# Last batch of an audio tower: bias sum in three blocks, halves added by a matrix product, result added from PSUM

## What was changed

A third matrix of constants is loaded, of 128x128: row p holds 0.5 in the two columns of channel p mod 64. GpSimd doubles it to ones (`spread`). The last batch's bias sum is split into three instructions, one for each block. Each block is multiplied with `spread` instead of transposed with the identity: the product has the frames on partitions, the halves added and each channel twice. VectorE adds each product straight from PSUM to both parities of `r` in one instruction. The other batches are as before, and so is the order of the two stores.

```diff
+            sp.dma_start(half2, consts[:, P:2 * P]).then_inc(half_in, 16)      # behind interp2, ahead of fc1_rows
...
+            pool.wait_ge(half_in, 16)
+            pool.tensor_tensor(spread, half2, half2, ALU.add).then_inc(spread_ok, 1)
...
+        d_last_ps = bank03[:, 0:NB, 0:C]
+            def spread_last():
+                pe.wait_ge(spread_ok, 1)
+                for j in range(NB):
+                    pe.wait_ge(u_ok, B + j)
+                    nc.tensor.matmul(d_last_ps[:, j, :], u_sb[1][:, P * j:P * j + P], spread, start=True, stop=True)\
+                      .then_inc(d_last, 1)
...
             project(7, 1)
-            transpose_change(7, 1)
+            spread_last()
...
-                nc.vector.scalar_tensor_tensor(u_sb[u][:, 0:NPE], u_ps[:, u, 0:NPE], fc2_bias[:, :],
-                                               ll_t[:, b, :].bitcast(FP32), ALU.add, ALU.subtract)\
-                  .then_inc(u_ok, 1)
+                for cols in ((slice(0, NPE),) if b < B - 1 else [slice(P * j, min(P * j + P, NPE)) for j in range(NB)]):
+                    nc.vector.scalar_tensor_tensor(u_sb[u][:, cols], u_ps[:, u, cols], fc2_bias[:, :],
+                                                   ll_t[:, b, cols].bitcast(FP32), ALU.add, ALU.subtract)\
+                      .then_inc(u_ok, 1)
...
+            def finish_last():
+                dve.wait_ge(r_ok, B + 1)
+                for j in range(NB):
+                    dve.wait_ge(d_last, j + 1)
+                    rv = r[:, B - 1, j, :, :]
+                    last = nc.vector.tensor_tensor(rv, d_last_ps[:, j, :].unsqueeze(1).broadcast_to(rv.shape), rv, ALU.add)
+                    if j >= NB - 2:
+                        last.then_inc(o_ok, 1)
...
             band_change(7, 1)
-            finish(7, 1)
+            finish_last()
```

More of the change, by code:

```diff
@@ L67, in tower_kernel @@
         interp2 = sb("interp2", [P, P])[:, :]
+        half2 = sb("half2", [P, P])[:, :]
+        spread = sb("spread", [P, P])[:, :]
         ident = sb("ident", [P, P])[:, :]
@@ L210, in tower_kernel @@
         change_ok, half_bias_ok, stored_last = sem("change_ok"), sem("half_bias_ok"), sem("stored_last")
+        half_in, spread_ok, d_last = sem("half_in"), sem("spread_ok"), sem("d_last")
         block = ctx.enter_context(nc.Block())
@@ L1037, in finish @@
                 dve.wait_ge(change_ok, b + 1)
[L1039 to L1044, removed]
+                for t in range(2):
+                    rv = r[:, b, :, t, :].rearrange("p j (c two) -> p j c two", two=2)
+                    cv = change[u][:, :, :].unsqueeze(3).broadcast_to(rv.shape)
+                    last = nc.vector.tensor_tensor(rv, cv, rv, ALU.add)
+                last.then_inc(o_ok, 1)
[6 more added lines that the diff above has]
+                    if j >= NB - 2:
+                        last.then_inc(o_ok, 1)
             add_attention(B - 1, 1)
```

## What the kernel has to compute

```python
# x: (8, 750, 80); C = 128 channels, T = 746 frames after the context, hidden 512
h = L0_tok(x)                          # 5-tap context product, relu, batch norm over (B, T)
h = h + attention(layernorm(h))        # softmax(z z^T) z over the T frames of each batch
h = h + ffn(layernorm(h))

def ffn(x):                            # x: (8, 746, 128)
    ll, lh, hl, hh = haar_dwt2(x)      # 2x2 blocks over frames and channels
    ll_up  = interp_linear_last(ll, 128)
    hid    = gelu(ll_up @ fc1_w.T + fc1_b)
    ll_new = hid @ fc2_w.T + fc2_b     # (8, 373, 64)
    return haar_idwt2(ll_new, lh, hl, hh)
```

## Baseline

| what | value |
|---|---|
| median of three runs | 215.24 us (214.82 to 215.44) |
| the profiled execution: its own time | 214.61 us |
| its span in the trace | 212.8 us |
| TensorE busy | 204.0 us, 96% of the span |
| VectorE busy | 136.9 us, 64% |
| ScalarE busy | 121.9 us, 57% |
| granted TensorE clock | 9 tenths or more in all 40 slices |
| chain that ended last | TensorE 91%, VectorE 5%, issue 2% |

### One profiled run, no edit

How to read it: one execution, slowest core, us unless ns; L and a number is a source line. 1 busy time by engine, 2 the same in 40 slices (tenths; PEclk the granted TensorE clock), 3 DMA queues, 4 the chain that set the end, 5 groups by cost and what they waited for, 6 DMA issues and landing times.

```text
span 212.8 us, 4276 instructions
## 1 busy us (share of the span) xinstructions
PE 204.0 (96%) x1429; PEld 166.0 (78%) x1429; DVE 136.9 (64%) x486; ACT 121.9 (57%) x208; POOL 4.5 (2%) x27
## 2 busy tenths in 40 slices
PE   7999999989899999999999999999999999999981
PEld 3899999964469869869879779779779689856650
DVE  1454334435363777868868868868868826499893
ACT  2553344336574278477487486496494598279430
POOL 2000000012200000000000000000000000000000
PEclk9999999999999999999999999999999999999999
DMA  5553420000000000000000000000000000004345
GB/s 142 133 115 79 114 63 0 0 0 0 3 3 0 0 3 0 2 3 0 0 0 0 0 0 0 0 0 0 0 0 0 3 2 0 0 0 150 131 136 163
DMA packets 14868, 6.62 MB, mean 31 GB/s; under 512 B 7912, under 2 KB 14792, under 8 KB 14856
## 3 DMA queue, kind: packets, MB, share of 16 engines
q1 hardware_dynamic: 14166, 5.82, 10.6%
q10 hardware_dynamic: 690, 0.65, 0.9%
HBM read 3.42 MB, written 3.06 MB: 30 GB/s over the span
## 4 chain that ended last, share of the span: by engine, by line
PE 91%; DVE 5%; issue 2%; POOL 1%; ACT 1%; DVEq 0%; ACTq 0%
PE bank L492 31%; PE bank L362 16%; PE bank L475 8%; PE bank L476 7%; PE bank L477 7%; PE bank L524 4%; PE bank L511 2%; PE bank L315 2%; PE bank L512 2%; PE bank L438 2%; PE bank L447 2%; PE bank L332 1%; PE bank L455 1%; PE bank L337 1%; PE bank L572 1%
## 5 line engine op out<-in xcount | busy, mean ns | idle before, releaser
L492 PE MATMUL bank<-z,e 128*128 128x129 f32 (+1 forms) x576 | 69.3, 276 | 0.0
L492 PEld LDWEIGHTS bank<-z,e 128*128 128x128 f32 (+1 forms) x576 | 67.3, 190 | 0.9
L675 ACT ACTIVATE e<-bank,shift_c 128x746 f32<-128x746 f32 x48 | 42.3, 883 | 25.5 <-PE bank L477 24.0
L476 PE MATMUL bank<-zt_lo,zt_hi 128*128 128x373 f16 x96 | 30.8, 321 | 0.2 <-DVE zt_lo L1003 0.2
L477 PE MATMUL bank<-zt_hi,zt_lo 128*128 128x373 f16 x96 | 30.8, 321 | 0.0
L475 PE MATMUL bank<-zt_hi 128*128 128x373 f16 x94 | 30.4, 323 | 0.2
L721 ACT ACTIVATE g<-bank,fc_bias 128x374 f32<-128x374 f32 x32 | 15.7, 573 | 11.0 <-PE bank L512 11.0
L636 ACT ACTIVATE y<-bank,bias_c 128x373 f32 (+1 forms) x16 | 9.1, 572 | 20.0 <-PE bank L362 20.0
L801 DVE BATCH_NORM_STATS2 bn<-y (+1 forms) x16 | 8.8, 548 | 18.0 <-ACT y L636 18.0
L689 ACT ACTIVATE n<-h,ln_off,ln_rstd 128x128 f32<-128x128 f32 x48 | 19.3, 487 | 0.0
L936 DVE TENSOR_SCALAR z<-h,ln_mean,ln_rstd 128x128 f32<-128x128 f32 x42 | 11.4, 343 | 10.3 <-ACT h L667 10.3
(11 more groups left out here) (139 smaller groups left out, 290.5 us busy)
## 6 DMA issues: line engine op xcount, KB each, us to landing
out<-r SPq DMA_DIRECT2D x7, 256.0 KB
xin<-in_x SPq DMA_DIRECT2D x8, 160.0 KB
out<-r SPq DMA_DIRECT2D x7, 117.0 KB
xin<-in_x SPq DMA_DIRECT2D x8, 74.4 KB
xin<-in_x SPq DMA_DIRECT2D x16, 32.0 KB
fc_rows<-in_L_ffn_fc_w SPq DMA_DIRECT2D x1, 256.0 KB, 3.0
out<-r ACTq DMA_DIRECT2D x1, 256.0 KB
xin<-in_x SPq DMA_DIRECT2D x8, 29.2 KB
```

The source lines that it names most:

```text
L476: nc.tensor.matmul(dst, zt_hi[:, at:at + P], zt_lo[:, cols], start=False, stop=False)
L492: last = nc.tensor.matmul(o_ps[:, par, j * (C + 1):(j + 1) * (C + 1)], e[0:rows, k, tile_cols(i):tile_cols(i) + P], z[zu][0:rows, k, :], s ...
L675: nc.scalar.activation(e[:, i, 0:T].rearrange("p (a n) -> p a n", a=2), s_ps[:, i % 2, :, 0:NP], ACT.Exp, bias=shift_c[:, :]).then_inc(e_o ...
```

## Timing with the edit

The edit hardly moved the run time (-0.21%).

The change gives 0.45 us: the ratio of the times is 0.9979, with a 95% interval of 0.997 to 0.9988. On 215 us that is 0.26 to 0.65 us, at most 0.3%. The executions of the changed kernel lie in two groups, 213.97 to 214.51 us (12 of 22) and 214.72 to 215.08 us (10), so a median also depends on the share of each.

The account below looks back on a forecast made before the run. The prediction took the VectorE-TensorE chain after the last projection as the bound, with only stores left behind it. It took 0.85 us off 215.24 for 214.4 us, range 213.8 to 215.1.

Parts of the forecast that it names:

- The chain at the end sets the time, and the reduce and the wait for transposes go off it: After the last projection, VectorE and TensorE alternate with nothing to hide behind; last batch's first store 0.84 us earlier.
- Three blocks of the bias sum end 0.32 us later than one sum: Last batch's bias sum on VectorE: three blocks end near 207.92 us, 0.32 later, from 2 x 0.29 + 0.345.
- The first product is there when VectorE is free: TensorE after the first block, ready since 207.34: its product should be there when VectorE is free, near 207.95 us.
- Two adds at 0.421 us: VectorE's adds of 128x256 before the last batch's first store: two at 0.421 us each end at 208.79.
- unless the store of batch 6 is still in the way: At the program's end: condition on the 0.85 us gain, that batch 6's store does not hold up the last one.
- The new load costs nothing: At the start: slack expected for 64 KB more; the strongest way to slower was TensorE starving, 2 us lost, 216.4 us.
- within 0.3%: Outcome for the whole time: change stays inside the 0.3% bound, which lies at 214.59 us; chance 0.33.
- faster: Outcome for the whole time: gain beyond the 0.3% bound, which lies at 214.59 us; chance 0.62.

## Afterwards

### Why the prediction was right in its mechanism and too large in its size

The main cause of the measured outcome: the shorter chain on VectorE and TensorE brings the last batch's store 0.79 us forward, and about 0.3 us of that is lost again, because this store then runs into the store of the batch before it. The change made the kernel 0.45 us faster (0.26 to 0.65). Without the store of batch 6 (the last batch is batch 7) it is 0.80 us faster (0.49 to 1.10), while leaving that store out of the old kernel makes no difference that shows (+0.13, -0.11 to +0.37). The intervals of 0.45 and 0.80 overlap, so the step from one to the other rests on the profiles as much as on the times. The profiles, each counted from the start of the last bias sum, since the time up to it differs from execution to execution:

| kernel | from the last bias sum to the last batch's first store | from there to the end | sum | measured against before |
|---|---|---|---|---|
| before | 2.64 | 3.17 | 5.81 | |
| before, without batch 6's store | 2.63 | 3.23 | 5.86 | +0.13 |
| before, with the new load alone | 2.64 | 3.13 | 5.77 | +0.26 |
| changed | 1.85 | 3.48 | 5.33 | -0.45 |
| changed, one load for both matrices | 1.85 | 3.37 | 5.22 | -0.17 |
| changed, one bias sum | 2.10 | 3.21 | 5.31 | -0.39 |
| changed, without batch 6's store | 1.86 | 3.2 | 5.06 | -0.80 |
| changed, without the second part of it | 1.85 | 3.16 | 5.01 | -0.73 |

All numbers are us; spans are known to 0.1, so the third and fourth columns are good to 0.05. The packets in the traces are finer, each with its queue and its time. From the first packet of the last batch's store to the end of its last one it takes 1.45 to 1.46 us in the six kernels in which the store before it, of batch 6 or, where that is left out, of batch 5, had ended at least 0.23 us earlier. It takes 1.74 us in the changed kernel and 1.59 in the one with one load for both matrices. In these two the first packet starts 0.04 and 0.05 us before batch 6's last one ends. So the meeting costs 0.28 us in the changed kernel and 0.13 in the other. For the kernel with one load, the sum promises 0.59 us against the old kernel, and 0.17 was measured (-0.04 to 0.41); that difference is open.

- **The chain at the end sets the time, and the reduce and the wait for transposes go off it.** Right. The forecast had the first store 0.84 us earlier; the profile shows 0.79.
- **Three blocks of the bias sum end 0.32 us later than one sum.** Nearly: 0.86 us against 0.61, so 0.25 later.
- **The first product is there when VectorE is free.** Missed by a little. VectorE is free at 207.37 + 0.86 = 208.23 and adds from 208.43. One block's product takes two matmuls, 287 ns on average; the wait is this row of the waits of VectorE in the kernel after (us in total, times, longest):

```profile
DVE r L1067 <- PE bank L588: 0.2, 1, 0.2
```

- **Two adds at 0.421 us.** Right: 417 ns for one, and with the overlap 0.79 us from the first add to the store's issue.
- **The gain stands "unless the store of batch 6 is still in the way".** This is the step that failed: the condition was named, but the sum went on with a gain of 0.85 as if the store were not in the way. It was. In the old kernel 0.65 us without a byte (five slices of 0.13) lay between the stores of batches 6 and 7. A store that comes 0.8 us sooner, with batch 6's store only 0.05 us sooner against it, has no room for that. This could have been read from the trace of the kernel before. The bytes of the last store start some 0.9 us after its issue either way; what grows is the time that they take, from 1.46 to 1.74 us.
- **The new load costs nothing.** Shown for the stage that it runs in: in all eight profiles the last bias sum starts 200.37 to 200.43 us after the first products, with the load or without. Not settled for the whole time: the kernel with the load alone measured +0.26 us, its interval just clear of zero, but its profile has the lateness ahead of the load's issue, and putting both matrices into one load brought nothing back (0.17 us faster than the old kernel, where the change gave 0.45). In the changed kernel there is little room for such a cost: 0.79 won and 0.28 lost leave 0.51, with 0.26 more lost it would be 0.25, and 0.45 was measured (0.26 to 0.65). No run shows a mechanism for it.
- **The time, 214.4 us, lies 0.1 from the measured 214.5, and the range holds it**; but that closeness is luck: the old kernel's median over 22 runs was 214.98 and not 215.24, so a start 0.26 us too high made up for most of a gain 0.40 too large. The gain is half of what was forecast, and "within 0.3%", to which the forecast gave 0.33, is what came, and not "faster", to which it gave 0.62.

Splitting the bias sum, by itself, cannot be seen in the time: with one sum the kernel was 0.39 us faster than the old one (0.13 to 0.67), with three blocks 0.45. The split brings the store 0.25 us forward, and there it meets batch 6's, which it did not with one sum. The product with the matrix of ones and the add from PSUM carry the gain.

### What to carry to other kernels

When a change brings the last store of a program forward, look at the data rate before it: the empty slices between the store before and the last one are the room that there is. With 0.23 us left between them nothing was lost here; where they met, 0.13 and 0.28 us were given back. To win the rest, the store of the batch before would have to go earlier or be smaller at that moment. No run here does that with the whole output: the one without the second part of batch 6's store, 0.73 us faster than the old kernel, leaves those rows unwritten, and it issues the first part 0.33 us earlier as well. Compare tails by the distance from a common instruction to the end of the span, not by times from the span's start, when the start of the program itself differs by some tenths of a microsecond.

### What the runs showed of the hardware

Two stores issued on different queues (SyncE's and ScalarE's) are not independent of each other. Where the later one's first packet started 0.04 us before the earlier one's last had ended, its bytes took 1.74 us, and 1.45 to 1.46 where at least 0.23 us lay between the two. The Trainium skill, "DMA: Bandwidth & Descriptors", section "Issuing engines are not separate DMA queues", says that transfers issued from several engines run on the same 16 DMA engines and interleave. The trace agrees: in the changed kernel, from 210.15 to 210.20 us, two packets of SyncE's queue and six of ScalarE's start, and using ScalarE's queue for the last store did not keep it clear of SyncE's. Why so short a meeting shows as a thin tail (126, 63, 47, 8 GB/s) at the end of the later store is open.

The first seven microseconds are not the same in every profile: the first three transposes of the weights took 0.49 us in the kernel before, 0.72 in the changed one and 0.85 in the old one with the new load alone, and the first products started between 6.56 and 7.32 us. A single one of these transposes took 270 to 273 ns in the kernel before and up to 421 in the other two; the rows give the granted clock there as 1.00 in all three, so they do not show the cause. Each is one execution of another kernel, but the runs of one kernel are spread as well, over about one microsecond (214.4 to 215.44 us before), twice the effect that was looked for, so a few runs of each would not show it.

The mean granted clock of the profiled execution after is 0.994, and 1.000 before. This costs TensorE nothing: its last product ends at 208.78 us, and the clock falls only behind it, to 0.50, the lower level of 1.2 GHz. Nor does it lengthen the last store: without batch 6's store the clock was at 0.50 from 211 us too, and the bytes took 1.45 us. In these rows of the kernel after (stretch, its length, busy time of PE, PEld, DVE, ACT and POOL, granted clock, DMA share, GB/s) it is still full in the first one and has fallen in the second:

```profile
209.00:210.00 1.00, 0.00 (x0) 0.00 (x0) 0.52 (x2) 0.00 (x0) 0.00 (x0) 1.00 0.86 276
...
211.00:212.00 1.00, 0.00 (x0) 0.00 (x0) 0.00 (x0) 0.00 (x0) 0.00 (x0) 0.50 0.43 118
```
